# Fourteen products of zeros on TensorE among the last turns and down products of a fused Mamba and FP4 FFN block

**Trace summary.** One profiled execution on the slowest core, in us unless ns is written; L12 is line 12 of the kernel. 1 busy time (PEld: TensorE's weight loads), 2 busy tenths in 40 slices (PEclk: granted clock), 3 DMA queues, 4 the chain that ended last, 5 costly groups with the idle time before them and its releaser, 6 DMA issues. The chain is left out here.

```text
span 200.0 us, 1888 instructions; the slowest of 8 cores (197.0 to 200.0 us)
## 1 busy us (share of the span) xinstructions
PE 145.1 (73%) x464; PEld 63.8 (32%) x464; DVE 173.7 (87%) x304; ACT 137.1 (69%) x212; POOL 155.2 (78%) x128
## 2 busy tenths in 40 slices
PE   7999998694423398964253359579699999898782
PEld 2433333220000043311000035335255553644571
DVE  0396989959999899999999999999979999689953
ACT  2145698989997566799969172997899990045340
POOL 1572669998999999959999994599799897292263
PEclk9999999789655559999555556999999999999968
DMA  5980000000000000000000000000000000000001
GB/s 129 180 279 1 0 0 3 3 0 0 0 0 0 2 0 0 2 0 0 0 0 0 0 0 0 3 0 0 0 2 2 0 3 0 0 0 2 2 3 52
DMA packets 2556, 3.34 MB, mean 17 GB/s; under 512 B 240, under 2 KB 1776, under 8 KB 2544
## 3 DMA queue, kind: packets, MB, share of 16 engines
q1 hardware_dynamic: 2256, 2.94, 6.1%
q10 hardware_dynamic: 288, 0.27, 0.5%
HBM read 2.95 MB, written 0.26 MB: 16 GB/s over the span
## 5 line engine op out<-in xcount | busy, mean ns | idle before, releaser
L885 ACT ACTIVATE weight<-lag,a_neg 128x512 f32<-128x512 f32 (+1 forms) x64 | 54.6, 924 | 8.6 <-DVE weight L1166 6.8
L1390 POOL TENSOR_TENSOR weight<-weight,u 128x1024 f32<-128x1024 f32 x22 | 51.0, 2361 | 2.4 <-ACT weight L885 2.4
L1166 DVE SCALAR_TENSOR_TENSOR weight<-weight,row_banks 128x512 f32<-128x512 f32 (+1 forms) x54 | 46.1, 899 | 1.8 <-POOL weight L1390 1.3
L1398 POOL TENSOR_TENSOR dt<-lag,xc 128x512 f32<-128x512 f32 x31 | 38.5, 1278 | 7.8 <-DVE lag L1201 5.2
L561 PE MATMUL row_banks<-bc_parts,pick_row 96*128 96x512 bf16 x48 | 20.8, 507 | 31.7 <-DVE weight L1166 30.5
L702 PE MATMUL kd_banks<-dt,packed 128*128 128x512 f32 x64 | 30.0, 595 | 0.1
L1385 POOL TENSOR_TENSOR weight<-weight,u 128x1024 f32<-128x1024 f32 x9 | 21.1, 2357 | 2.1 <-ACT weight L885 2.1
L561 PEld LDWEIGHTS row_banks<-bc_parts,pick_row 96*128 96x128 bf16 x48 | 3.6, 105 | 53.2 <-DVE weight L1166 42.7
L939 ACT ACTIVATE weight<-dt,a_neg 128x512 f32<-128x512 f32 x30 | 20.1, 727 | 0.0
L1201 DVE TENSOR_TENSOR_SCAN lag<-weight,h,kd_banks 128x512 f32<-128x512 f32 x16 | 19.6, 1264 | 0.0
L1201 DVE TENSOR_TENSOR_SCAN lag<-weight,h,row_banks 128x512 f32<-128x512 f32 x14 | 17.0, 1256 | 0.1
(11 more groups left out here) (165 smaller groups left out, 274.4 us busy)
## 6 DMA issues: line engine op xcount, KB each, us to landing
gate<-in_w_ffn SPq DMA_DIRECT2D x1, 560.0 KB, 9.9
taps_bc<-in_taps SPq DMA_DIRECT2D x2, 256.0 KB, 7.0
pre_t<-in_x_pre SPq DMA_DIRECT2D x1, 512.0 KB, 10.9
pre_t<-in_x_pre SPq DMA_DIRECT2D x1, 257.5 KB, 4.0
seg_t<-in_x_seg SPq DMA_DIRECT2D x1, 257.5 KB, 8.3
x_res<-in_x_rows SPq DMA_DIRECT2D x1, 256.0 KB, 7.5
out<-out_rows SPq DMA_DIRECT2D x4, 64.0 KB, 1.5
packed<-in_pack ACTq DMA_DIRECT2D x1, 137.5 KB, 6.1
```

The lines of the kernel that those rows point to most:

```text
L885: fn(weight_at(c, s, half), lag[:, half, tokens(c)], ACT.Exp, scale=a_neg[:, half, s:s + 1]).then_inc(w_ready, 1)
L1166: V.scalar_tensor_tensor(w, w, 1.0, by, ALU.mult, ALU.mult, accum_out=acc[:, c, half, s:s + 1]).then_inc(acc_done, 1)
L1390: G.tensor_tensor(w, w, u[:, half, tokens(c)], ALU.mult).then_inc(z_weighted, 1)
L1398: G.tensor_tensor(prod_at(s, half), h_at(s, half), c_row_at(s), ALU.mult).then_inc(prod_ready, 1)
```

**Timings so far.**

- median of 3 runs: 201.78 us (200.87 to 211.97)
- profiled execution, its own time: 201.75 us
- its span, slowest core (core 2): 200.0 us
- spans of the 8 cores: 197.0 to 200.0 us
- mean granted TensorE clock, cores 0 to 2: 0.851
- busy: PE, DVE, ACT, POOL: 145.1, 173.7, 137.1, 155.2 us
- start of the last `turn_qh` of tile 0, core 2: 186.47 us
- VectorE's last quantising step of tile 3 ends: 191.94 us
- the chain that ended last: PE's share of its last stretch: 190.93 to 195.33 us
- last instruction of DVE ends: 198.01 us

**Task.**

```python
def fp4_quant_dequant(x):            # blocks of 16 along the last dim
    xb = x.reshape(shape[:-1] + (shape[-1] // BLOCK, BLOCK))
    scale = jnp.maximum(jnp.max(jnp.abs(xb), axis=-1, keepdims=True) / 6.0, 1e-12)
    idx = jnp.searchsorted(_MID, jnp.abs(xb / scale))
    return (_GRID[idx] * jnp.sign(xb / scale) * scale).reshape(shape)

def fp4_linear(x, w):
    return jnp.einsum('bsk,nk->bsn', fp4_quant_dequant(x), fp4_quant_dequant(w))

x = _layernorm(x + mamba(x, ...))    # x: (2, 2048, 128)
gate = fp4_linear(x, w_gate)         # w_gate, w_up: (352, 128)
y = fp4_linear(x, w_up)
h = jax.nn.silu(gate) * y
x = _layernorm(x + fp4_linear(h, w_down))   # w_down: (128, 352)
```

**Modification.** Fourteen products of zeros (128 x 128 by 128 x 384, bf16) are issued by TensorE in the last part of the FFN: 1 ahead of `down(0)` and 3 behind it, 6 ahead of `down(1)`, 2 between the add of tile 2 and the turn of tile 3, and 2 between the add of tile 3 and `down(2)`. They write the turn bank of tile 3 (the last two that of tile 0). They carry no waits and signal nothing.

```diff
@@ -116,6 +116,7 @@
 WARM_SILU = 4
 WARM_X = (16, 0, 0, 0)
 WARM_H = (4, 2, 2, 0)
+WARM_DOWN = ((1, 3), (6, 0), (2, 2))
 QSTEPS = 8
 Q_ABS = 5
 
@@ -795,11 +796,15 @@
             for g in range(2):
                 turn_qh(g)
                 add_x1(g)
+                stay_warm(turn_h_at[3], WARM_DOWN[g][0])
                 down(g)
+                stay_warm(turn_h_at[3], WARM_DOWN[g][1])
             turn_qh(2)
             add_x1(2)
+            stay_warm(turn_h_at[3], WARM_DOWN[2][0])
             turn_qh(3)
             add_x1(3)
+            stay_warm(turn_h_at[0], WARM_DOWN[2][1])
             down(2)
             down(3)
```

**Estimate beforehand.** VectorE's quantising bounds the end until about 190.9 us, then TensorE alone; terms given as 4.9 us end at 195.8 instead of 195.99 us, GpSimd adds 0.1 us: gain 0.2 to 0.3 us. Predicted 201.4 us, range 200.6 to 202.3 us.

**After the run.** Change in run time: -0.36%.

| | before | after |
|---|---|---|
| median | 201.74 us (20 runs) | 200.99 us (20 runs) |
| ratio | | 0.9964, 95% interval 0.9952 to 0.9975 |
| spans of the 8 cores, profiled execution | 197.0 to 200.0 us | 196.4 to 199.2 us |
| mean granted clock, slowest core | 0.851 | 0.861 |

The kernel is 0.36% faster, 0.73 us by the ratio (0.0036 x 201.74), and the interval goes from 0.5 to 1.0 us.

The account below looks back on a forecast made before the run.

Parts of the forecast that it names:

- TensorE is the bound from the second down group on: End of the kernel: the chain of waits is TensorE alone from 190.93 to 195.33 us.
- VectorE's quantising ahead of it is untouched: Until about 190.9 us VectorE's quantising of the last tiles bounds the kernel's end, and the change leaves that alone.
- the clock would stay up: Behind 186 us TensorE is almost never idle, so its clock stays at 1.00 instead of 0.50 for some 3 us.
- the six products would delay the second down group by at most 0.1 us: Ahead of the second down group: six products take 1.14 us of a 1.05 us gap, delay 0.1 us at most.
- the sum: TensorE's pieces at full clock from 190.93 us, given as 4.9 us, ending at 195.8 where it was 195.99 us.
- the four products between the last turns and downs would eat most of what the clock gives back: Last turns and downs: two pairs at 0.4 us each eat most of about 1 us; gain 0.2 to 0.3 us in all.
- 1.8 us were put down at full clock: Both last down groups, at full clock: about 1.8 instead of 1.93 us.
- GpSimd's deviations would no longer queue: Behind tile 2, which ends some 0.4 us earlier: GpSimd's deviations no longer queue, adding 0.1 us of gain.
- 0.4 us was forecast: End of tile 2 in the kernel's last part: some 0.4 us earlier than before.
- The other side: Clock falls anyway; four products on the path cost 0.32 us each, delay 1.4 us: 203.2 us. No separate chance given.

**Why the direction was right and the gain too small.**

(The first down group is the three down products of tile 0, the second those of tile 1, the last two those of tiles 2 and 3. The chain of waits is the chain of work that ended last, followed back from each step to what released it.)

**The main cause.** The change is faster because products of zeros in TensorE's idle gaps, ahead of the second down group, keep its granted clock at 1.00 (2.4 GHz) where it fell to 0.50 (1.2 GHz) for some 3 us, in the one part of the FFN's end where TensorE alone is the chain of waits. On the slowest core, from the start of the second down group to the end of the last, TensorE took 5.06 us before and takes 4.38 us after; VectorE's last instruction ends 0.69 us earlier against that start, and the measured gain is 0.73 us. With only the ten products ahead of the second down group kept, the clock held on all eight cores and the kernel took 0.9969 of the time before; with only the four between the last turns and downs it fell on seven cores of eight and the kernel took 1.0046; with all fourteen behind the last down group it was 1.0010, so it is not the mere presence of the instructions.

**That TensorE is the bound from the second down group on, and that VectorE's quantising ahead of it is untouched: right.** In both kernels the second down group starts 3.33 to 3.35 us behind the first on every core, and the chain of waits of the slowest core is TensorE alone from there to the end of the down group of tile 2.

**That the clock would stay up: right.** It did on all eight cores. The Trainium skill, page "TensorE: Matmul & The Clock Gate", section "A second HAM failure mode: psum-queue depth-cycling", tells that short, frequent idle times between groups of matmuls can make the clock swing, not only long ones. The trace of the kernel before agrees: on its slowest core no idle gap in the 20 us ahead of the fall is over 1.05 us.

**That the six products would delay the second down group by at most 0.1 us, put into the sum as 0.1 us: no delay came.** They take 1.14 us where the gap was 1.05 us, but rows of matmuls overlap: the six start at 189.65 us, 0.17 us before the row of the add ends (189.43 + 0.39), and end at 190.79 us, ahead of the down group at 190.87 us.

**That the four products between the last turns and downs would eat most of what the clock gives back, and leave 0.2 to 0.3 us: this step failed.** The clock gives back 1.01 us (5.06 against 4.05 us with the ten alone), about as forecast, but the four take only 0.33 us of it: of the 0.66 us that the two pairs take in the chain, 0.22 us fill a wait for GpSimd's last quantised tile and 0.11 us come back in the turn behind them. Three faults hid this.

- The sum was built from durations of the timeline, and those of matmuls overlap. In the chain of the changed kernel a pair of products of zeros is 0.33 us, not 0.4; a turn and an add are 0.77 us for tile 2 and 0.66 us for tile 3, not 0.8 twice.
- The largest error is in the last two down groups: 1.8 us were put down at full clock, against 1.93 us before. But those 1.93 us were partly at half clock (the group of tile 2 takes 1.06 us in the chain of before, 0.68 us after); at full clock the row of both groups is 1.50 us, and 1.34 us in the chain (193.91 to 195.25 us). A core of the kernel before whose clock did not fall showed the 1.50 us already.
- The terms as listed (0.1 + 0.94 + 2 x 0.8 + 2 x 0.4 + 1.8) add up to 5.2 us, not to the 4.9 us given. That is longer than the 5.06 us of before, so the terms gave a loss of 0.2 us and not the gain that was forecast: that the direction came out right is luck in the arithmetic, though the mechanism behind it was right. The forecast time, 201.4 us, was 0.38 us under the 201.78 us of before, more than the 0.2 to 0.3 us worked out for it. The measured terms, 0.94 + 0.77 + 0.33 + 0.66 + 0.33 + 1.34, add up to the 4.38 us of the trace within 0.01 us.

**That GpSimd's deviations would no longer queue, worth 0.1 us: this did not come.** The down group of tile 2 ends 0.68 us earlier against the start of the second down group (0.4 us was forecast), but from its end to VectorE's last instruction it is 2.67 us, where it was 2.68 us.

**The other side, a clock that falls anyway with the four paid at half speed, at 203.2 us: did not come, but it is real.** With the four alone the kernel was 0.46% slower, not the 0.7% of that forecast: the first pair costs 0.64 us in the chain, as forecast for half clock, the second 0.35 us, as the clock is back at 1.00 by then.

**What the four between the last turns and downs are worth.** Nothing for the clock; they cost 0.33 us in TensorE's stretch and 0.20 us up to VectorE's last instruction, since without them the chain of waits runs through GpSimd's last quantised tile and its deviations. In the times this is too small to be shown (a ratio of 0.9969 without them, 0.9965 with them, each within 0.2%).

**What to carry to other kernels.**

Where TensorE is the chain in a short stretch behind gaps, read the granted clock by microseconds and on every core: in this kernel, products of zeros in the gaps ahead of the stretch kept it from half speed at no cost in the chain (the down group behind them starts no later), and the four in the smaller gaps were enough. Put none on the path itself: here they came too late for the clock, and a pair cost 0.64 us where it had fallen, against 0.33 us where it had not. For the price at full clock, look for a core or a stretch in the same trace where the clock held, and add pieces of the chain of waits, not rows of overlapping matmuls.

**What the hardware showed beyond that.**

The gaps alone do not decide the fall. In the three kernels with the gaps left open (0.34, 0.58 and 1.05 us: the kernel before, and those with the products only between the last turns and downs or only behind the last down group) the clock fell on 19 cores of the 23 read and held on 4, behind the same gaps to 0.02 us. In the five profiles with four, six, ten or fourteen products in place it held on 40 of 40. Four products, rows of 0.33 and 0.65 us in the two smaller gaps, were enough.

The four cores that held have one thing in common, 60 us earlier: there the clock was at 0.50 for 3.4 us, beginning at 126 to 128 us. On none of the 19 cores where it fell at the end was it so. The microsecond from 128 us of the kernel before shows this, core 7 (held) first, then core 2 (fell). Behind the length of the stretch the columns are the busy time of TensorE, its weight loads, VectorE, ScalarE and GpSimd, then the granted clock:

```profile
128.00:129.00 1.00, 1.00 (x6) 0.66 (x5) 1.00 (x2) 1.00 (x3) 1.00 (x2) 0.50 0.00 0
```

```profile
128.00:129.00 1.00, 1.00 (x10) 0.79 (x8) 1.00 (x2) 1.00 (x3) 1.00 (x2) 1.00 0.08 16
```

What links the earlier fall to the clock at the end was not tested, and it need not be a cause. It does sharpen the count. Of the 40 cores with products in the gaps, 4 also have the earlier fall and might have held without them; the other 36 held, against none of 19. The Trainium skill, page "TensorE: Matmul & The Clock Gate", section "What's actually happening", says that the activity monitor runs freely against the kernel's start, so that the moment of a change varies. The traces agree that it varies: on the cores of the kernel before where the clock fell, it fell 0.3 to 0.8 us behind the start of the second down group. That this decides which cores hold was not tested.
